# Attention on dense transposed probabilities, in parts of 64x32, with a split output projection

## The diff under test

The block-diagonal copy goes: the transposed probabilities are stored dense, 128x512 at a time, in half the space, without zeros and memsets. Scores go to other rows and columns of PSUM so that the two sequences of a pair end up on the partitions 0-63 and 64-127 of the transposed probabilities. Attending becomes 64 matmuls per turn on 64 rows x 32 columns of the array, each with 64 moving columns, in place of 32 on 128x32 with 128 moving columns. beta is applied per sequence (four VectorE instructions per turn instead of two). One part of the output projection stands between the two sets of transposes, and its copies are split likewise. In the last turn, half of a feed-forward product stands between the transposes, and the gate and up products of block 2 stand ahead of the output projection. In the linear stage, the adapters' product of the next chunk stands ahead of the last tile. The query bias has its own place and is loaded early; the second group of exponentials of the routed attention is split around the first copy.

```diff
-        beta = at("beta", 1536, [B // 2], F32)
+        beta = at("beta", 1024, [B], F32)
...
-        prob = at("prob", o, [NP_, NH0, S], F32); o += 8192
-        probT = at("probT", o, [NP_, NH0, P], F32); o += 16384
+        prob = at("prob", o, [NP_, KD, 2, 2, S], F32); o += 8192
+        probT = at("probT", o, [NP_, NH0 // 2, P], F32); o += 16384
...
-        bias_sb = at("bias_sb", AS, [(NHQ + 2 * NHKV) * HD], F32)
+        bias_sb = [at("bias_q", AB + 16384, [NHQ * HD], F32), at("bias_kv", AS + 8192, [2 * NHKV * HD], F32)]
...
             sp.dma_start(wv_sb[:, :, :], wv).then_inc(qkv_in, 16)
+            sp.dma_start(bias_sb[0][:, :], bias[:, 0:NHQ * HD]).then_inc(bias_in[0], 16)
...
-            for n in range(2):
-                cols = slice(n * NHQ * HD, (n + 1) * NHQ * HD)
-                sp.dma_start(bias_sb[:, cols], bias[:, cols]).then_inc(bias_in[n], 16)
+            sp.dma_start(bias_sb[1][:, :], bias[:, NHQ * HD:2 * NHQ * HD]).then_inc(bias_in[1], 16)
             for sb in range(NSB):
                 sp.wait_ge(sel_in[sb], 16)
             sp.dma_start(wo_sb[:, :, :], wo).then_inc(wo_in, 16)
...
             sp.wait_ge(qkv_done, 14)
+            sp.wait_ge(qkv_read, 13)
             sp.dma_start(wd_sb[:, 0:WD_EARLY, :], wdown[:, 0:WD_EARLY, :]).then_inc(wd_in, 16)
...
-            nc.gpsimd.memset(probT[:, 1, :, :], 0.0).then_inc(zeroed, 1)
-            nc.gpsimd.memset(onesr[:, :], 1.0).then_inc(zeroed, 1)
+            nc.gpsimd.memset(onesr[:, :], 1.0).then_inc(ones_made, 1)
...
             def scores(c):
                 pe.wait_ge(q_copied, 2 * c + 2)
                 pe.wait_ge(k_copied, 2 * c + 2)
-                for e in range(KD):
+                for half in range(KD // 2):
                     for b in range(BC):
-                        j, t = b % 2, b // 2
-                        for r in range(2):
-                            rows = slice(64 * r, 64 * r + 64)
-                            at_col = (e % 2) * 256 + t * P
-                            mm = nc.tensor.matmul(PS[64 * j:64 * j + 64, 2 * r + e // 2, at_col:at_col + P],
-                                                  qT[rows, e, b * S:(b + 1) * S], kbd[rows, e, b, :], start=True,
-                                                  stop=True, skip_group_check=True)
+                        for a in range(2):
+                            e = 2 * half + a
+                            for r in range(2):
+                                rows = slice(64 * r, 64 * r + 64)
+                                out = PS[64 * a:64 * a + 64, 2 * r + half, :].rearrange("p (h c) -> p h c", h=2)
+                                mm = nc.tensor.matmul(out[:, :, b * S:(b + 1) * S],
+                                                      qT[rows, e, b * S:(b + 1) * S], kbd[rows, e, b, :], start=True,
+                                                      stop=True, skip_group_check=True)
                 mm.then_inc(s_done, 1)
 
-            def prob_transposes(c):
-                for t in range(NP_):
-                    pe.wait_ge(p_normed, 2 * c + t + 1)
-                    for m in range(NH0 // 2):
-                        mm = nc.tensor.transpose(PS[:, 2 * t + m // 4, (m % 4) * P:(m % 4 + 1) * P],
-                                                 prob[:, t, 2 * m:2 * m + 2, :].rearrange("p a b -> p (a b)"),
-                                                 ident[:, :])
-                    mm.then_inc(pt_done, 1)
+            def prob_transposes(c, t):
+                pe.wait_ge(p_normed, 2 * c + t + 1)
+                for m in range(NH0 // 2):
+                    mm = nc.tensor.transpose(PS[:, 2 * t + m // 4, (m % 4) * P:(m % 4 + 1) * P],
+                                             prob[:, t, m // 2, m % 2, :, :].rearrange("p j k -> p (j k)"), ident[:, :])
+                mm.then_inc(pt_done, 1)
 
             def attend(c):
                 if c == NCA - 2:
@@ -767,23 +770,32 @@
                 pe.wait_ge(v_copied, 2 * c + 2)
                 for t in range(NP_):
                     pe.wait_ge(pt_copied, 2 * c + t + 1)
-                    for h in range(NH0):
-                        e, r = h // 4, h // 2 % 2
-                        mm = nc.tensor.matmul(PS[32 * (h % 4):32 * (h % 4) + 32, o_bank(c) + t, e * P:(e + 1) * P],
-                                              v_sb[:, c % 2, t, h * HD0:(h + 1) * HD0], probT[:, t, 8 * r + 2 * e + h % 2, :],
-                                              start=True, stop=True, skip_group_check=True)
-                    mm.then_inc(pv_done, 1)
+                    for e in range(KD):
+                        for j in range(2):
+                            rows = slice(64 * j, 64 * j + 64)
+                            for hh in range(4):
+                                h = 4 * e + hh
+                                at_col = e * P + t * S
+                                mm = nc.tensor.matmul(PS[32 * hh:32 * hh + 32, o_bank(c) + j, at_col:at_col + S],
+                                                      v_sb[rows, c % 2, t, h * HD0:(h + 1) * HD0],
+                                                      probT[rows, t, 4 * (hh // 2) + 2 * (e // 2) + hh % 2, (e % 2) * S:(e % 2 + 1) * S],
+                                                      start=True, stop=True, skip_group_check=True)
+                mm.then_inc(pv_done, 1)
+
+            def out_project_tile(c, e):
+                out = PS[:, y_bank(c) + e // 2, (e % 2) * CA:(e % 2 + 1) * CA]
+                n = 0
+                for k in range(KD):
+                    for a, b in PASSES:
+                        mm = nc.tensor.matmul(out, w_sb[3][a][:, k, e * P:(e + 1) * P], oT[b][:, k, :],
+                                              start=(n == 0), stop=(n == 3 * KD - 1))
+                        n += 1
+                if e % 2:
+                    mm.then_inc(wo_done, 1)
 
             def out_project_half(c, bank):
...
             def out_project_half(c, bank):
                 for e in (2 * bank, 2 * bank + 1):
-                    out = PS[:, y_bank(c) + bank, (e % 2) * CA:(e % 2 + 1) * CA]
-                    n = 0
-                    for k in range(KD):
-                        for a, b in PASSES:
-                            mm = nc.tensor.matmul(out, w_sb[3][a][:, k, e * P:(e + 1) * P], oT[b][:, k, :],
-                                                  start=(n == 0), stop=(n == 3 * KD - 1))
-                            n += 1
-                mm.then_inc(wo_done, 1)
+                    out_project_tile(c, e)
...
                 queries(i + 1)
                 if i:
-                    out_project(i - 1)
-                prob_transposes(i)
+                    out_inputs(i - 1)
+                    out_project_half(i - 1, 0)
+                prob_transposes(i, 0)
+                if i:
+                    out_project_half(i - 1, 1)
+                prob_transposes(i, 1)
                 values(i + 1)
                 attend(i)
...
-            prob_transposes(NCA - 2)
-            out_project_half(NCA - 3, 1)
+            prob_transposes(NCA - 2, 0)
+            out_project_tile(NCA - 3, 2)
+            prob_transposes(NCA - 2, 1)
+            out_project_tile(NCA - 3, 3)
             attend(NCA - 2)
             scores(NCA - 1)
             values(NCA - 1)
             out_project(NCA - 2)
             pe.wait_ge(v_copied, 2 * NCA)
             gate_up(0, 0, 0)
-            prob_transposes(NCA - 1)
+            prob_transposes(NCA - 1, 0)
             pe.wait_ge(y_copied, 2 * NCA - 2)
             gate_up_inputs(0, 1, 0)
             gate_or_up(0, 1, 0, 0)
+            prob_transposes(NCA - 1, 1)
+            gate_or_up(0, 1, 0, 1).then_inc(gu_done, 1)
             attend(NCA - 1)
-            gate_or_up(0, 1, 0, 1).then_inc(gu_done, 1)
+            gate_up(0, 2, 0)
             out_project(NCA - 1)
...
                 for d in range(KD):
+                    if isinstance(s, int) and s == 0 and d >= 2:
+                        pe.wait_ge(y_copied, 2 * NCA - 3 + d)
...
-            def linear_chunk(c):
+            def adapters_in(c):
                 pe.wait_ge(x1_hi, c + 1)
                 pe.wait_ge(x1_lo, c + 1)
                 if c:
@@ -938,10 +958,14 @@
                                               start=(n == 0), stop=(n == 3 * KD - 1))
                         n += 1
                 mm.then_inc(xa_done, 1)
+
+            def linear_chunk(c):
                 if c == 0:
                     pe.wait_ge(acc_added, NCF * len(GROUPS))
                 for t in range(NT):
                     m = NT * c + t
+                    if t == NT - 1 and c + 1 < NCF:
+                        adapters_in(c + 1)
...
-            def copy_prob(c):
-                if c == 0:
-                    act.wait_ge(zeroed, 1)
-                    act.wait_ge(zeroed_low, 1)
-                for t in range(NP_):
-                    act.wait_ge(pt_done, 2 * c + t + 1)
-                    for h in range(2):
```

(142 more changed lines are left out.)

## The computation

```python
q = proj(hidden_states, Wq) * beta          # 16 heads, head_dim 32
k = proj(hidden_states, Wk)
v = proj(hidden_states, Wv)
scores = jnp.einsum('bhqd,bhkd->bhqk', q, k) / np.sqrt(HEAD_DIM)
scores = jnp.where(causal, scores, jnp.finfo(scores.dtype).min)
attn = jax.nn.softmax(scores, axis=-1)
out = jnp.einsum('bhqk,bhkd->bhqd', attn, v)
y = jnp.einsum('bsd,ed->bse', out, Wo)      # then the first feed-forward: w = lut[idx]
```

## The kernel as it stood

| | |
|---|---|
| time, median of 3 runs (range) | 885.94 us (885.35 to 887.36) |
| the profiled execution: time, span | 887.96 us, 886.2 us |
| TensorE (PE) busy | 853.3 us, 96% |
| VectorE (DVE), ScalarE (ACT) busy | 668.5 us, 378.6 us |
| granted TensorE clock, mean | 0.99 |
| TensorE's waits at the probability transposes | 5.1 us in 5 waits, the longest 1.9 us |
| attending (L772), busy in all eight turns | 15.6 us, 512 instructions |
| scores (L746), busy in all eight turns | 15.8 us, 512 instructions |
| ScalarE's copies of transposed probabilities (L1226) | 37.3 us, 64 copies of 64x512, 582 ns each |

### One profiled run, no edit

One profiled execution on the slowest core, in us unless ns is written; L12 is line 12 of the kernel. 1 busy time (PEld: TensorE's weight loads), 2 busy tenths in 40 slices (PEclk: granted clock), 3 DMA queues, 4 the chain that ended last, 5 costly groups with the idle time before them and its releaser, 6 DMA issues.

```text
span 886.2 us, 13659 instructions
## 1 busy us (share of the span) xinstructions
PE 853.3 (96%) x5384; PEld 716.2 (81%) x5384; DVE 668.5 (75%) x825; ACT 378.6 (43%) x829; POOL 8.5 (1%) x14
## 2 busy tenths in 40 slices
PE   7899999999999999989999999999999999997997
PEld 6899999998878788877888888888788445787996
DVE  5798887898898998798998885534454777877764
ACT  5776877678752222121221212222222112776562
POOL 1000000000000000000000000000000000000000
PEclk9999999999999999999999999999999999997999
DMA  8102111210624101010010101002736533621000
GB/s 276 43 26 67 45 47 43 67 43 20 214 88 186 36 0 36 1 36 18 18 37 1 55 0 61 1 0 106 285 119 237 200 145 143 284 97 47 1 0 24
DMA packets 26162, 69.79 MB, mean 79 GB/s; under 512 B 3200, under 2 KB 11776, under 8 KB 24064
## 3 DMA queue, kind: packets, MB, share of 16 engines
q1 hardware_dynamic: 25632, 67.53, 21.3%
q0 software_dynamic: 480, 1.57, 0.5%
HBM read 55.98 MB, written 13.11 MB: 78 GB/s over the span
## 4 chain that ended last, share of the span: by engine, by line
PE 74%; DVE 13%; ACT 6%; DMA 4%; issue 2%; SPq 1%; POOL 0%; DVEq 0%; ACTq 0%
PE PS L826 22%; PE PS L877 11%; PE PS L1121 5%; PE PS L1013 5%; PE PS L732 4%; PE PS L955 4%; PE PS L670 4%; ACT prob L1213 4%; PE PS L783 3%; PE PS L1133 2%; PE PS L1058 2%; PE PS L746 2%; PE PS L772 1%; DMA h_dram<-h_tile 1%; DVE spare L1513 1%
## 5 line engine op out<-in xcount | busy, mean ns | idle before, releaser
L826 PE MATMUL PS<-ys,wtabA 128*128 (+1 forms) x576 | 135.3, 390 | 0.8 <-DVE hf L1729 0.8
L826 PEld LDWEIGHTS PS<-ys,wtabA 128*128 128x128 f32 x576 | 107.6, 188 | 24.2 <-issue 1.3
L1300 ACT ACTIVATE sg<-PS 128x512 f32<-128x512 f32 x42 | 25.2, 599 | 187.8 <-PE PS L826 187.8
L826 PE MATMUL PS<-ys,wtabB 128*128 (+1 forms) x384 | 89.7, 389 | 0.0
L826 PEld LDWEIGHTS PS<-ys,wtabB 128*128 128x128 f32 x384 | 72.1, 188 | 15.0
L670 PE MATMUL PS<-xs,w_sb 128*128 128x256 f32 x672 | 82.3, 284 | 0.1
L670 PEld LDWEIGHTS PS<-xs,w_sb 128*128 128x128 f32 x672 | 80.9, 192 | 1.4 <-issue 1.4
L1213 ACT ACTIVATE prob<-prob,negmax 128x64 f32<-128x64 f32 x256 | 62.9, 336 | 8.7 <-DVE negmax L1657 8.6
L877 PE MATMUL PS<-hs,wtabA 128*128 128x512 f32 x272 | 66.5, 389 | 0.0
L1729 DVE TENSOR_TENSOR hf<-sg,PS 128x512 f32<-128x512 f32 x42 | 28.9, 689 | 43.7 <-PE PS L826 23.3
L877 PEld LDWEIGHTS PS<-hs,wtabA 128*128 128x128 f32 x272 | 51.1, 188 | 10.6
(11 more groups left out here) (228 smaller groups left out, 1450.6 us busy)
## 6 DMA issues: line engine op xcount, KB each, us to landing
idx_raw<-in_idx SPq DMA_DIRECT2D x22, 384.0 KB, 3.0
y_dram<-yc SPq DMA_DIRECT2D x8, 512.0 KB, 3.8
y_raw<-y_dram SPq DMA_DIRECT2D x4, 1024.0 KB, 8.3
h_dram<-h_tile SPq DMA_DIRECT2D x16, 256.0 KB, 2.0
out_rows<-out_tile SPq DMA_DIRECT2D x16, 256.0 KB, 2.1
wo_sb<-in_wo SPq DMA_DIRECT2D x1, 4096.0 KB, 13.5
wg_sb<-in_wgate SPq DMA_DIRECT2D x2, 2048.0 KB, 9.0
wu_sb<-in_wup SPq DMA_DIRECT2D x4, 1024.0 KB, 7.7
```

The source lines that it names most:

```text
L826: mm = nc.tensor.matmul(PS[:, 4 + 2 * (f % 2) + q, :], w[a][:, q * D + k * P:q * D + (k + 1) * P], ys[b][:, k, bass.ds(c * CF, CF)], start ...
```

## On the chip

New time over old: 1.0121, so slower.

The changed kernel takes 896.99 us (median of 4 runs, 896.8 to 897.97); the kernel before, in the same sessions, 886.53 us. The ratio is 1.0121 with a 95% interval of 1.0109 to 1.0134: slower by about 10.5 us. The profiled executions have spans of 895.0 us and 886.2, so they show 8.8 us of it: that of the kernel before took 887.96 us, 1.4 more than its median.

What follows compares the result with a forecast made beforehand. TensorE was taken to bound the kernel wherever the change acts. The terms summed to 3 - 1 + 3.5 = 5.5 us, of which 4.5 were counted: from 885.9 to 881.5 us, range 874 to 891.

Steps and rivals of the forecast that it cites:

- 3 us gained at the transposes: Probability transposes of the attention turns: output projection between the two sets removes about 3 us of 5.1 us of waits.
- nothing either way from attending: Attending in each turn: array work halves, weight loads and instructions double; a draw at 1.96 us as before.
- 1 us lost in the last turn: End of last turn: attending ends after the gate product, so split, silu and product come later; about 1 us lost.
- 3.5 us gained in later stages: Later stages: early query bias 1.4 us, split exponentials 1.2 us, adapters a tile earlier 0.9 us; 3.5 us gained.
- the early load of the query bias: Later stages: loading the query bias early takes away the 1.4 us wait for the turned tile.
- a way to about 894 us: Attending: each small instruction still costs 27 ns, 3.5 us per turn, 13 us more in all; slower overall given 0.25.
- The split exponentials: Later stages, routed attention: splitting the exponentials takes away 1.2 us.
- The adapters' product, computed a tile earlier: Linear stage: adapters computed a tile earlier take away a 0.9 us wait.

## Looking back

### Why the prediction was wrong

The forecast was 881.5 us and faster; the kernel took 897.0 and was slower. It added four terms: 3 us gained at the transposes, nothing either way from attending, 1 us lost in the last turn, 3.5 us gained in later stages. Two steps failed outright: the early load of the query bias was put at 1.4 us gained with nothing against it, and attending at nothing, with no thought for the instructions that it takes. The cost of the last turn was sized at a third of what it was. The loss has these three causes, each shown by an edit alone, together 10.4 us: the query bias loaded early (3.5 us when put back), the fast matmuls that outran the instruction fetch (3.8 us when spread out), and the new order of the last turn (3.1 us when put back). With all three edits the kernel took 887.1 us against 886.8 before. The forecast also named a way to about 894 us, near the measured time, but by small instructions that stay slow; they got fast, and that the two times are near is chance.

**The early bias.** The forecast counted 1.4 us gained, because a wait in the routed block ended with that load. It didn't ask what else shares the queue at the new place. The load's megabyte went ahead of the linear stage's stores of tiles; ScalarE could overwrite the first tile only 15.4 us after its store was issued instead of 12.3, and TensorE waited 3.94 us instead of 0.86, after which 12 products took 4.57 us instead of 3.01. The counted gain came as well (the wait for the turned tile is gone), but it is smaller. With the load put back alone the wait was 0.32 us and the kernel took 893.5 us. This step had the wrong sign.

**Attending.** The forecast called it a draw at 1.96 us per turn. The feared way to the other side, that each small instruction would still cost 27 ns, did not happen: 128 matmuls took 1.48 us, their starts 10 ns apart on average. (The 27 ns are the distance of the starts too; 1.96 us through 64 is 31. And 8 times the 1.5 us between the forecast's 3.5 and 1.96 us is 12, not 13.) The 27 ns were no price of an instruction. In the kernel before, transposes on the whole array, with the same 128 moving columns, start 110 ns apart (8 in 1.04 us, 273 ns each), and attending on four parts of it a quarter of that. By the Trainium skill, page "TensorE: Matmul & The Clock Gate", section "Part 3: Packing small matmuls — row/col tiling", matmuls on different parts of the array run at the same time; the trace agrees, with 10 ns between the starts of instructions that last 216 ns each, on eight parts and with half the columns. So attending itself gained 0.5 us per turn.

What the forecast lacked is what such a rate asks of the instruction supply. Each matmul comes with a load, so the 128 matmuls of a turn are 256 instructions, in 1.5 us. TensorE stood idle 5.6 us in six gaps of the scores behind attending, with no semaphore to wait for. The gaps lie three times 256 instructions apart, to within one, and each ends 2.2 to 2.7 us after a 16 KB packet of instructions had set out. With attending spread between the slower products of the values, the same instructions in another order, the gaps went and the kernel took 893.2 us. With twelve instructions more per turn, six gaps became one, which stood where the count of instructions puts it. The Trainium skill, page "Runtime: NRT & Kernel Launch", section "Instruction fetch mechanics", says that an engine's instructions come in blocks of 16 KiB, 256 instructions, while the block before is executed, and that the cost of crossing into a block is "mostly hidden". The trace agrees with the size (38 packets, 0.62 MB) and not with the hiding: here the crossing cost 0.5 to 1.25 us, six times. At the old 27 ns per matmul and load, 256 instructions (128 pairs) last 3.4 us, and in the kernel before, the scores behind attending show no gap.

**The last turn.** The forecast counted 1 us lost, since attending, moved behind the gate product, holds up the split, the silu and the product that block 2 needs. That mechanism is there, but 3.3 us were measured in the stretch. TensorE waited 3.86 us and went on 32.6 us after the turn's first score instead of 31.0. What the forecast left out was the clock: behind the wait the granted clock was 0.65 between 258 and 261 us, and 24 products took 7.36 us instead of 5.63. VectorE's low part of y came 1.0 us late as well; this wait is there with the old order too, and what makes it is open. With the old order alone the kernel took 893.9 us.

**The transposes.** 3 us were expected, and the waits fell by 1.5 us, from 5.1 to 3.6. The forecast took it that half of the projection between the two sets would cover the waits. Those of turns 3 and 5 did not go (0.62 and 0.59 us against 0.36 each): the first transposes now stand 3 us earlier, so the projection between the sets hides only what it had hidden before. In turn 6 the wait went from 1.85 to 0.64 us, and in the last turn from 0.86 to nothing.

**The later stages.** The split exponentials gave 0.6 us of the expected 1.2 (the wait is now 0.66). The adapters' product, computed a tile earlier, was expected to give 0.9; with the bias late the wait there is 0.3 us, so it may have given 0.6. It wasn't tried by itself.

### What to carry to other kernels

A load that is moved earlier goes ahead of everything that is issued after it on the same queue: look at which store or load follows there and who waits for that one. When many small matmuls run side by side, count instructions as well as columns; here a run of 128 in 1.5 us outran the instruction fetch, and slower products mixed in between hid it, at a price of 0.3 us per turn in these products and longer waits at the transposes. Filling a wait of TensorE with work that depends on the same late chain can make the wait longer (3.86 us here instead of 1.68), and a long wait can cost again in the clock behind it (1.7 us here).

### What the hardware showed

- TensorE can be without instructions though no semaphore holds it. The gaps had the same places, to the matmul (behind 24, 29, 35, 40, 46 and 51 of the 64 of the scores), in three traces of kernels whose code for the turns is the same, while their lengths varied from 0.5 to 1.6 us.
- Twelve more instructions per turn took six such gaps away and left one, of 1.24 us (890.4 us in a single run, against 897.0): a change that adds work can be faster by where it moves the block boundaries.
- Waits of 3.86 and 3.94 us were each followed by some microseconds at the lower level of the clock (1.7 and 1.6 us lost), waits of 1.68 and 2.07 us at the place of the first by none. The length of the wait alone doesn't tell: in the feed-forward of the kernel before, 24 products behind a wait of 2.32 us took 7.34 us (granted clock 0.77 between 393.6 and 401 us) where others took 5.6, while in the kernel with three more score products the same ones took 5.75 us behind a wait of 2.45 us.
